# The expert stages of the first batch placed between stages of the second attention

### Which function is being tuned?

```python
x = _L0(x, ...)   # twice "H = 4V": V 512, H 2048, 8 sequences of 256 tokens
    q, k, v = x @ Wq, x @ Wk, x @ Wv
    attn = softmax(einsum('btd,bTd->btT', q, k) * V**-0.5)
    attn_out = einsum('btT,bTd->btd', attn, v) @ Wp + bp
    cms_out = gelu(attn_out @ cW1 + cb1) @ cW2 + cb2 + one_hot(target_codes, V)
    modifier = gelu(concat([attn_out, cms_out]) @ mW1 + mb1) @ mW2 + mb2
    out = clip(x + cms_out + modifier, 0.0, 1.0)
x = _L1(stream, out, ...)   # 3 experts, one for each sequence, BN 256
    h = gelu(einsum('bsh,bhk->bsk', x, W_down[stream]) + b_down[stream])
    h = einsum('bsk,bkh->bsh', h, W_up[stream]) + b_up[stream] + x
    h = (h - mean(h)) * rsqrt(var(h) + 1e-5)      # over the 512 features
    return h * ln_w[stream] + ln_b[stream]
```

### What was edited?

Expert stages of the first batch are issued between stages of the second attention on TensorE, ScalarE and VectorE, with their weights, activations and norm rows at new places in SBUF and other PSUM banks. Semaphores that counted four features' worth together (`tr_mm`, `pv_mm`, `x_h`, `ao_done`) are split one for each. `dve_norm` is split into `dve_stats` and `dve_norm`; in the second attention the norm of pair 0 stands before the first MLP weights are split, that of pair 1 after the last t tile. In both batches the first two quads of the MLP are issued interleaved, with their weights split earlier. At the end of the kernel, pieces 0 and 1 are loaded and split within the last quads, and both `down` stand before both `up`. The code below is cut; what is left out is addresses, banks and wait conditions.

```diff
         def pe_attention(pe, b):
             n = 2 * b
             if b == 0:
-                pe_tr(pe, n, 0)
+                pe_tr(pe, n)
             pe_y(pe, n)
-            pe_tr(pe, n + 1, 0)
+            pe_tr(pe, n + 1)
             pe_y(pe, n + 1)
             pe_scores(pe, n)
             pe_values(pe, n)
+            if b:
+                pe_down(pe, n - 2)
             pe_scores(pe, n + 1)
             pe_values(pe, n + 1)
+            if b:
+                pe_up(pe, n - 2)
+                pe_down(pe, n - 1)
             pe_probs_T(pe, n)
             pe_probs_T(pe, n + 1)
-            pe_attend(pe, n, 4)
-            pe_attend(pe, n + 1, 0)
-
-        def pe_expert(pe, bb):
-            for pp in range(2):
-                n = 2 * bb + pp
-                b0 = 4 + 2 * pp
-                if bb == 0:
-                    pe.wait_ge(ao_done, 4 * (2 * bb + 2) + 4)
+            pe_attend(pe, n)
+            if b:
+                pe_up(pe, n - 1)
+            pe_attend(pe, n + 1)
+
...
+            for which in (1, 2):
+                first(0, which)
+            for which in (1, 2):
+                first(1, which)
+            for which in (5, 6):
+                first(0, which)
+            second(0, 7)
+            for which in (5, 6):
+                first(1, which)
+            for which in (4, 3):
+                second(0, which)
+            for it in range(2, QB + 2):
+                new, old, dn = it < QB, it - 1 < QB, has_l2(it - 2)
                 for step, which in enumerate((1, 2, 7, 5, 6, 4, 3)):
...
                 pe_attention(pe, b)
-                if b:
-                    pe_expert(pe, b - 1)
                 pe_mlp(pe, b)
-            pe_expert(pe, NBAT - 1)
+            pe_down(pe, 2 * NBAT - 2)
+            pe_down(pe, 2 * NBAT - 1)
+            pe_up(pe, 2 * NBAT - 2)
+            pe_up(pe, 2 * NBAT - 1)
...
         def act_attention(act, b):
             n = 2 * b
             act_x(act, n)
-            act_tiles(act, y_mm, 4 * n, 4, lambda k: y_hi[0][:, k, :], y_h)
-            act_x(act, n + 1)
-            act_tiles(act, y_mm, 4 * n + 4, 4, lambda k: y_hi[1][:, k, :], y_h)
-            act_exps(act, n)
-            act_tiles(act, v_mm, 4 * n, 4, lambda k: vv_hi[:, 0, k, :], v_h)
-            act_exps(act, n + 1)
-            act_tiles(act, v_mm, 4 * n + 4, 4, lambda k: vv_hi[:, 1, k, :], v_h)
-            nc.scalar.activation(warm[:, :], bias[:, 0:1], ACT.Gelu)
-            act_probs_T(act, n)
-            act_probs_T(act, n + 1)
             if b:
                 act_expert_piece(act, b - 1, 0)
                 act_expert_piece(act, b - 1, 1)
-                act_xp(act, 2 * b - 2)
+            act_tiles(act, y_mm, 4 * n, 4, lambda k: y_hi[0][:, k, :], y_h)
+            act_x(act, n + 1)
+            if b:
                 act_expert_piece(act, b - 1, 2)
                 act_expert_piece(act, b - 1, 3)
-            act_ao(act, n, 4)
+            act_tiles(act, y_mm, 4 * n + 4, 4, lambda k: y_hi[1][:, k, :], y_h)
+            if b:
+                act_xp(act, n - 2)
+            act_exps(act, n)
+            act_tiles(act, v_mm, 4 * n, V_BANK[n], lambda k: vv_hi[0][:, k, :], v_h)
+            if b:
+                act_down(act, n - 2)
+                act_expert_piece(act, b - 1, 4)
+                act_expert_piece(act, b - 1, 5)
+            act_exps(act, n + 1)
+            if b:
+                act.wait_ge(xd_out, 32 * b)
+            act_tiles(act, v_mm, 4 * n + 4, V_BANK[n + 1], lambda k: vv_hi[1][:, k, :], v_h)
+            nc.scalar.activation(warm[:, :], bias[:, 0:1], ACT.Gelu)
+            if b:
+                act_xp(act, n - 1)
+                act_expert_piece(act, b - 1, 6)
+                act_expert_piece(act, b - 1, 7)
+                act_down(act, n - 1)
+            act_probs_T(act, n)
+            act_probs_T(act, n + 1)
+            act_ao(act, n)
+            act_w1_first(act, b, 0, 0)
+            act_w1_first(act, b, 0, 1)
+            act_w1_second(act, b, 0)
             act_t(act, b, 0, "B11")
             act_t(act, b, 0, "B21")
-            if b == 0:
-                act_w1_first(act, b, 0, 0)
-            act_ao(act, n + 1, 0)
+            act_ao(act, n + 1)
+            act_w1_first(act, b, 1, 0)
             act_t(act, b, 0, "T1")
-            if b:
-                act_down(act, 2 * b - 2)
-                act_expert_piece(act, b - 1, 4)
-                act_expert_piece(act, b - 1, 5)
-                act_xp(act, 2 * b - 1)
+            act_w1_first(act, b, 1, 1)
             act_t(act, b, 0, "T2")
-            if b:
-                act_expert_piece(act, b - 1, 6)
-                act_expert_piece(act, b - 1, 7)
-                act_w1_first(act, b, 0, 0)
-            act_w1_first(act, b, 0, 1)
...
         def dve_attention(dve, b):
             n = 2 * b
             if b == 0:
                 dve_x_lo(dve, n)
+            else:
+                dve_expert_piece(dve, b - 1, 0)
+                dve_expert_piece(dve, b - 1, 1)
             dve_tiles(dve, y_h, 4 * n, 4, lambda k: y_hi[0][:, k, :], lambda k: y_lo[0][:, k, :], y_l)
             dve_x_lo(dve, n + 1)
             if b == 0:
                 dve_columns(dve)
+            else:
+                dve_expert_piece(dve, b - 1, 2)
+                dve_expert_piece(dve, b - 1, 3)
             dve_tiles(dve, y_h, 4 * n + 4, 4, lambda k: y_hi[1][:, k, :], lambda k: y_lo[1][:, k, :], y_l)
+            if b:
+                dve_xp(dve, n - 2)
             dve_softmax(dve, n)
-            dve_tiles(dve, v_h, 4 * n, 4, lambda k: vv_hi[:, 0, k, :], lambda k: vv_lo[:, 0, k, :], v_l)
+            dve_tiles(dve, v_h, 4 * n, V_BANK[n], lambda k: vv_hi[0][:, k, :], lambda k: vv_lo[0][:, k, :], v_l)
+            if b:
+                dve_h3(dve, n - 2)
+                dve_expert_piece(dve, b - 1, 4)
+                dve_expert_piece(dve, b - 1, 5)
             dve_softmax(dve, n + 1)
-            dve_tiles(dve, v_h, 4 * n + 4, 4, lambda k: vv_hi[:, 1, k, :], lambda k: vv_lo[:, 1, k, :], v_l)
+            dve_tiles(dve, v_h, 4 * n + 4, V_BANK[n + 1], lambda k: vv_hi[1][:, k, :], lambda k: vv_lo[1][:, k, :], v_l)
+            if b:
+                dve_xp(dve, n - 1)
+                dve_z(dve, n - 2)
+                dve_expert_piece(dve, b - 1, 6)
+                dve_expert_piece(dve, b - 1, 7)
+                dve_h3(dve, n - 1)
             dve_probs_T(dve, n)
             dve_probs_T(dve, n + 1)
             if b:
-                dve_expert_piece(dve, b - 1, 0)
-                dve_expert_piece(dve, b - 1, 1)
-                dve_xp(dve, 2 * b - 2)
-                dve_expert_piece(dve, b - 1, 2)
-                dve_expert_piece(dve, b - 1, 3)
+                dve_stats(dve, n - 2)
+                dve_norm(dve, n - 2)
+            dve_s(dve, b, 0)
+            dve_w1_first(dve, b, 0)
+            dve_w1_second(dve, b, 0)
             dve_t(dve, b, 0, "B11")
             dve_t(dve, b, 0, "B21")
-            if b == 0:
-                dve_s(dve, b, 0)
+            if b:
+                dve_z(dve, n - 1)
+            dve_s(dve, b, 1)
             dve_t_sum(dve, b, 0, "T1")
             dve_t_sum(dve, b, 0, "T2")
+            dve_w1_first(dve, b, 1)
             dve_t(dve, b, 0, "T1")
-            if b:
-                dve_h3(dve, 2 * b - 2)
-                dve_expert_piece(dve, b - 1, 4)
-                dve_expert_piece(dve, b - 1, 5)
-                dve_xp(dve, 2 * b - 1)
             dve_t_sum(dve, b, 0, "T3")
             dve_t(dve, b, 0, "T2")
-            if b:
-                dve_z(dve, 2 * b - 2)
-                dve_expert_piece(dve, b - 1, 6)
-                dve_expert_piece(dve, b - 1, 7)
-                dve_s(dve, b, 0)
-            dve_w1_first(dve, b, 0)
             dve_t(dve, b, 0, "T3")
             dve_t_sum(dve, b, 0, "T4")
             dve_t(dve, b, 0, "B22")
-            if b:
-                dve_h3(dve, 2 * b - 1)
-                dve_norm(dve, 2 * b - 2)
-                dve_z(dve, 2 * b - 1)
             dve_t(dve, b, 0, "T4")
             if b:
-                dve_norm(dve, 2 * b - 1)
+                dve_stats(dve, n - 1)
+                dve_norm(dve, n - 1)
...
+                if it == QB and b + 1 == NBAT:
+                    dve_expert_piece(dve, b, 0)
+                    dve_expert_piece(dve, b, 1)
+            if b + 1 == NBAT:
+                dve_xp(dve, 2 * b)
             dve_evac(dve, b, QB - 1, 7)
             dve_clip(dve, 2 * b + 1)
 
         def dve_expert_last(dve):
             bb = NBAT - 1
-            for k in range(4):
+            dve_xp(dve, 2 * bb + 1)
+            for k in (2, 3, 4, 5):
                 dve_expert_piece(dve, bb, k)
-            dve_xp(dve, 2 * bb)
             dve_h3(dve, 2 * bb)
-            dve_expert_piece(dve, bb, 4)
-            dve_expert_piece(dve, bb, 5)
-            dve_xp(dve, 2 * bb + 1)
+            for k in (6, 7):
+                dve_expert_piece(dve, bb, k)
```

(191 more changed lines are left out.)

421 lines of the change are left out of this document (208 added, 213 removed).

### Where does the old version spend its time?

One profiled execution on the slowest core, in us unless ns is written; L12 is line 12 of the kernel. 1 busy time (PEld: TensorE's weight loads), 2 busy tenths in 40 slices (PEclk: granted clock), 3 DMA queues, 4 the chain that ended last, 5 costly groups with the idle time before them and its releaser, 6 DMA issues. The chain is left out here.

```text
span 1162.1 us, 13902 instructions
## 1 busy us (share of the span) xinstructions
PE 1068.1 (92%) x4985; PEld 888.7 (76%) x4985; DVE 811.5 (70%) x1413; ACT 498.9 (43%) x879; POOL 6.5 (1%) x11
## 2 busy tenths in 40 slices
PE   8997699999998899999998569999999979999955
PEld 7787588888876688887888557888887758888754
DVE  4343886777587688867335888777658868787757
ACT  4434654444354443433336535454425444433231
POOL 0000000000000000000000000000000000000000
PEclk9999899999999899999999889999999989999978
DMA  6400221210143222307305242212024223233051
GB/s 218 181 1 1 73 73 37 73 37 20 72 163 109 86 96 90 111 19 288 87 6 124 77 138 76 113 37 73 18 73 161 77 72 143 73 127 109 1 163 73
DMA packets 55518, 103.69 MB, mean 89 GB/s; under 512 B 3166, under 2 KB 31898, under 8 KB 51354
## 3 DMA queue, kind: packets, MB, share of 16 engines
q1 hardware_dynamic: 55360, 102.78, 26.4%
q10 hardware_dynamic: 90, 0.02, 0.0%
HBM read 81.82 MB, written 20.97 MB: 88 GB/s over the span
## 5 line engine op out<-in xcount | busy, mean ns | idle before, releaser
L925 DVE TENSOR_TENSOR acc<-bank,acc 128x512 f32<-128x512 f32 x224 | 154.2, 689 | 84.8 <-PE bank L216 84.6
L214 PE MATMUL bank<-ta_hi,w_lo 128*128 128x512 f32 x448 | 179.7, 401 | 34.2 <-DVE w_lo L819 20.2
L592 ACT ACTIVATE sbc<-sbc,bias 128x512 f32<-128x512 f32 x112 | 81.1, 724 | 296.2 <-DVE sbc L895 232.1
L214 PE MATMUL bank<-hid_hi,w_lo 128*128 128x512 f32 x512 | 201.0, 393 | 1.4 <-DVE acc L922 1.3
L215 PE MATMUL bank<-hid_hi,w_hi 128*128 128x512 f32 x512 | 200.0, 391 | 0.0
L216 PE MATMUL bank<-hid_lo,w_hi 128*128 128x512 f32 x512 | 199.9, 390 | 0.0
L215 PE MATMUL bank<-ta_hi,w_hi 128*128 128x512 f32 x448 | 178.1, 398 | 0.0
L216 PE MATMUL bank<-ta_lo,w_hi 128*128 128x512 f32 x448 | 177.5, 396 | 0.0
L214 PEld LDWEIGHTS bank<-ta_hi,w_lo 128*128 128x128 f32 x448 | 86.2, 192 | 56.8 <-DVE w_lo L819 21.2
L895 DVE TENSOR_TENSOR sbc<-bank,sbc 128x512 f32<-128x512 f32 x144 | 97.9, 685 | 42.8 <-PE bank L216 42.8
L214 PEld LDWEIGHTS bank<-hid_hi,w_lo 128*128 128x128 f32 x512 | 96.7, 189 | 24.3 <-issue 3.3
(11 more groups left out here) (158 smaller groups left out, 1565.4 us busy)
## 6 DMA issues: line engine op xcount, KB each, us to landing
w_raw<-in_L_cond_mW SPq DMA_DIRECT2D x48, 512.0 KB, 3.9
w_raw<-in_L_cond_cW SPq DMA_DIRECT2D x32, 512.0 KB, 4.4
pre_d<-sbc SPq DMA_DIRECT2D x10, 1024.0 KB, 4.6
sbc<-pre_d SPq DMA_DIRECT2D x10, 1024.0 KB, 7.3
x_raw<-in_x SPq DMA_DIRECT2D x4, 1024.0 KB, 6.2
e_raw<-in_L_cond_W_down SPq DMA_DIRECT2D x8, 512.0 KB, 8.0
e_raw<-in_L_cond_W_up SPq DMA_DIRECT2D x8, 512.0 KB, 4.0
proj_hi<-aw_hi SPq DMA_DIRECT2D x2, 1024.0 KB, 10.8
```

The source lines that it names most:

```text
L214: nc.tensor.matmul(dst, w_l, a_h, start=start, stop=False, **kw)
L592: nc.scalar.activation(dst, dst, ACT.Gelu, **kw).then_inc(g_done[key], 1)
L925: nc.vector.tensor_tensor(dst, bank[:, :], dst, ALU.add).then_inc(evac, 1)
```

### How fast was the old version?

| what | before |
|---|---|
| time, median of 3 runs | 1159.69 us (1159.37 to 1159.9) |
| profiled execution, its own time | 1163.9 us |
| span of the trace | 1162.1 us |
| TensorE matmul busy | 1068.1 us (92%) |
| VectorE busy | 811.5 us (70%) |
| ScalarE busy | 498.9 us (43%) |
| GpSimd busy | 6.5 us (1%) |
| mean granted TensorE clock | 0.967 |

### Did it help?

Change in run time: -2.4%.

| | before | after |
|---|---|---|
| time, median of 4 runs each, on one chip | 1159.8 us | 1132.79 us (1131.84 to 1133.84) |
| ratio to before, 95% interval | 1 | 0.9764 (0.9747 to 0.9781) |
| span of the profiled execution | 1162.1 us | 1132.1 us |
| mean granted TensorE clock | 0.967 | 0.977 |

The account below looks back on a forecast made before the run. TensorE was taken to bound the MLP quads, VectorE the second MLP's start from 640 to 700 us. Gains of 17 there, 6 in the first batch and 6 at the end sum to 29: 1159.7 to 1131 us, range 1115 to 1147.

Parts of the forecast that it names:

- 13 us of the idle time and 4 us of clock around the second MLP's start, 17 in all: From 640 to 700 us: 13 of 22.4 us TensorE idle time go, and 4 of 6.6 us lost to clock return.
- The wait part: From 640 to 700 us, TensorE's 22.4 us of idle time shrink to some 9, a gain of 13 us.
- The clock part: From 640 to 700 us, shorter gaps bring back 4 of the 6.6 us lost to a clock below full.
- Work moves into the second attention, where VectorE is half idle, as the reason: Work moves into the second attention, TensorE nearly full, VectorE about half idle, so one's surplus covers the other; supports the 17 us.
- 9 us stay idle, since VectorE still does the norms: At the second MLP's start, some 9 of 22.4 us idle stay: norms precede the first and third quads' weight splits.
- The strongest rival: VectorE's added work delays softmax and value halves from 580 to 640 us, costing 25 us: about 1162 us; slower given 0.07.
- The interleaved first quads bring 6 us in the first batch: From 100 to 140 us, 12.6 us idle: four products needing only B11 and B21 cover part of T1's wait, 6 us.
- In the MLP quads TensorE sets the time, and the change leaves their products as they are, so nothing is gained there: Within the MLP quads, TensorE sets the time and its products are unchanged; the sum held no gain from there.
- 6 of 13.2 us at the end: At the kernel's end, the 13.2 us wait for xp mostly goes, but only 6 us of it reach the end.

### Why was the prediction right in its total and wrong in its parts?

The total came out: 1131 us predicted, 1132.8 measured, 29 us of gain against 27. That is partly luck: three terms of the sum missed, and their errors cancelled. By stretches of the two traces, cut at points of equal work, the 30.0 us of span are 12.8 around the second attention and the second MLP's start, 8.6 within the two MLPs (4.6 and 4.0), 2.9 at the first MLP's start and 5.7 at the end.

*Main cause.* The largest part, 12.8 us, lies between the second attention's first y product and the second MLP's first second-layer product (149.5 to 136.7 us). Two causes share it nearly evenly. One is the order of loads: pair 1's norm rows, and a wait for their space, no longer stand in front of the expert weight pieces 4 to 7 on SyncE. In the kernel before with this wait and these six loads alone moved, the stretch took 143.4 us, 6.1 less, and the kernel 0.9952 of its time. The other is the new order of work: expert stages inside the attention and paired first quads bring 5.6 us together, as the changed kernel's stretch took 142.3 us with both undone. About 1 us is in neither, which is no more than traces differ by. In TensorE's idle time the shares are less even: 3.6 us for the loads, which brought 2.4 us of clock besides, and 7.9 us for the order of work, which lost 2.3 us to the clock.

*13 us of the idle time and 4 us of clock around the second MLP's start, 17 in all.* The wait part was nearly right: idle time in the prediction's own window, 640 to 700 us, fell from 22.4 to 12.0 us, and in the stretch of equal work from 26.0 to 13.9, by 12.1. The clock part was the mis-sized term. Busy time times one less the clock was 6.6 us before; after it is 15.22 x 0.05 = 0.76 in the window from 640 to 660 us and 12.91 x 0.37 = 4.78 in that from 660 to 680, 5.5 in all. So 1 us came back and not 4, and over the stretch of equal work busy time fell by 0.7 us only. There are still two long waits, of 4.0 and 6.9 us where there had been two of 9; behind each, matmuls of 512 columns start 0.43 us apart for about 5 us in place of 0.23, the step of the lower of the two levels, 1.2 against 2.4 GHz. The Trainium skill, in "TensorE: Matmul & The Clock Gate", section "Wait — 56ns, not 53.3ns?", gives 426.7 ns start to start for 512 columns on a cold array; the trace's 0.43 us agrees.

*Work moves into the second attention, where VectorE is half idle, as the reason.* It is a reason for 5.6 of the 12.8 us of that stretch, less than half. Placement and pairing also proved not to add: placement alone 2.1 us, pairing alone nothing, both 5.6. With neither, TensorE waits 8.7 us for pair 1's h3 (what its `up` stage reads) and 9.3 for the first MLP weights; with pairing alone 12.7 for h3 and 4.6 later; with placement alone 15.1 for the weights. So what one removes mostly comes back in the other's wait as long as that one is left. The prediction did not look at the load queue at all, though the trace before had the sign: ScalarE waiting 5.6 us for a load of down weights, with an idle VectorE behind it.

*9 us stay idle, since VectorE still does the norms.* Right in kind; 12.0 us stayed in that window. With the first batch's norm left out the stretch from the second attention's first y product to the second MLP's first second-layer product took 128.7 us, 8.0 less, and TensorE's wait of 6.9 us for a c sum shrank to 0.6. The strongest rival, that VectorE would choke the attention itself, did not come: from 543 to 652 us no wait of TensorE is longer than 1.3 us, and all of them come to 2.8.

*The interleaved first quads bring 6 us in the first batch.* Wrong in size and in cause. The first MLP's first second-layer product came 2.9 us sooner (142.1 us), and with the interleaving undone it was as early (141.0 us). With the interleaving undone and the old wait put back, in which the first weights and their sums wait until the last reader of the attention values is done, it moved to 143.7, and TensorE's wait for the first weights went from 6.4 to 8.8 us. What brought that start forward is that the sums have space of their own and the first quad's weights share theirs with pair 0's values only. Idle time up to that point fell by 5.3 us, near the 6 predicted, but 2.4 us of busy time came back by the clock.

*In the MLP quads TensorE sets the time, and the change leaves their products as they are, so nothing is gained there.* This step failed, though the products did stay: 8.6 us came from there and the sum had none. TensorE's idle time fell by only about 2.5 us in the two stretches; the rest is its busy time for the same products (395.0 to 391.8 and 392.5 to 389.6 us), which goes with the clock. The change also turns a condition, which decides where VectorE splits the next weights at the turn to the middle phase. With the condition put back alone, the first MLP's stretch took 3.5 us more and the second's 1.3, and the kernel 0.9786 of before in place of 0.9764. Before, TensorE waited 4.1 us at that turn in each MLP, with the clock at 0.66 in the 10 us window over it. The remaining 3.8 us of the two stretches were not isolated. What is left of that wait (1.5 us of it went without the condition), its share of clock, and an earlier start of y behind the transposes may lie in them; none of this is shown.

*6 of 13.2 us at the end.* Right, 5.7 us by the traces (60.3 to 54.6 us): the first `down` no longer waits, but the second starts after 7.7 us without work. The profile names no releaser for these; weight pieces 4 and 5 were issued only at 1086.1 us, and VectorE's split of the first of them ended at 1092.4, 0.1 us before that `down`. No run tested this part alone.

### What carries over to other kernels?

Read the order in which transfers are issued as closely as that of the engines: loads that are needed late, and a wait for their space, delay all loads issued behind them. Here the wait cost about 2.2 us and issuing six loads 4.8, and moving them was worth as much in that stretch as rearranging the attention on three engines. When several waits follow each other, undo changes both singly and together before giving one of them the gain. A scratch or weight buffer that shares space with an earlier stage's operands ties the start of one stage to the last reader of the other.

### What did the runs show of the hardware?

A wait of 4.1 us between matmuls left the clock at 0.66 in the window of 10 us over it, while 2.6 us at the same place left 0.83 in one MLP and 1.00 in the other, and 0.6 us left 1.00; so the length of a wait alone does not settle what it costs. A wait removed can give back more than its length or less. With the first batch's norm left out, TensorE idled 5.6 us less between the second attention's first y product and the second MLP's first second-layer product, and was busy 2.4 us less for the same matmuls, with a clock of 0.92 in place of 0.63 in the window from 660 to 680 us. With the expert stages placed in the attention and the first quads paired, it idled 7.9 us less there than without both, and was busy 2.3 us more. The Trainium skill says in "TensorE: Matmul & The Clock Gate", section "What's actually happening", that the lower clock is the default and activity releases it; the fall behind the longer gaps and the return once matmuls run again agree with that.
